# Query maxima in strides of four within a half, and their row written by two transfers

**Profile.** One profiled execution on the slowest core, in us unless ns is written; L12 is line 12 of the kernel. 1 busy time (PEld: TensorE's weight loads), 2 busy tenths in 40 slices (PEclk: granted clock), 3 DMA queues, 4 the chain that ended last, 5 costly groups with the idle time before them and its releaser, 6 DMA issues.

```text
span 1460.2 us, 25508 instructions
## 1 busy us (share of the span) xinstructions
PE 1384.1 (95%) x7289; PEld 517.5 (35%) x7289; DVE 1162.9 (80%) x1297; ACT 790.0 (54%) x1512; POOL 994.2 (68%) x501
## 2 busy tenths in 40 slices
PE   3698999999999999999999999999999999998876
PEld 1233333343434333343434333333433334342324
DVE  6786888888788888878788888878788888879544
ACT  3254555555555555555555555646555555555464
POOL 4479766868486676858586677858677686848641
PEclk9699999999999999999999999999999999999999
DMA  5412131220403122220313122130313122040002
GB/s 159 87 22 60 37 70 33 58 58 22 87 22 80 26 61 51 57 59 15 80 36 80 22 58 58 39 77 15 80 36 68 34 58 58 21 87 24 1 26 62
DMA packets 70209, 76.00 MB, mean 52 GB/s; under 512 B 27204, under 2 KB 36936, under 8 KB 69928
## 3 DMA queue, kind: packets, MB, share of 16 engines
q1 hardware_dynamic: 68736, 74.69, 22.8%
q10 hardware_dynamic: 1448, 1.00, 0.3%
HBM read 22.56 MB, written 2.36 MB: 17 GB/s over the span
## 4 chain that ended last, share of the span: by engine, by line
PE 47%; issue 23%; POOL 22%; DVE 5%; ACT 2%; DMA 1%; POOLq 1%; SPq 0%; ACTq 0%; DVEq 0%
PE O L389 16%; PE S L377 9%; POOL SA L677 9%; PE S L378 8%; PE M L398 5%; POOL T L653 5%; PE TILE L307 3%; PE TILE L331 3%; POOL STAGE L664 3%; POOL YR L656 2%; DVE MX L603 2%; ACT PF L512 1%; PE TILE L323 1%; PE TILE L313 1%; POOL WRAW L293 1%
## 5 line engine op out<-in xcount | busy, mean ns | idle before, releaser
L677 POOL TENSOR_TENSOR SA<-PF 128x1024 f32<-128x1024 f32 x256 | 663.2, 2598 | 369.1 <-DVE SUM L610 306.9
L512 ACT ACTIVATE PF<-S 128x512 f32<-128x512 f32 x1024 | 555.7, 596 | 457.2 <-PE S L378 455.6
L603 DVE TENSOR_REDUCE MX<-M 128x1 f32<-128x1024 f32 x508 | 597.7, 1218 | 179.6 <-PE M L398 179.5
L389 PE MATMUL O<-PF,V 128*64 128x512 f32 x2048 | 498.3, 608 | 0.0
L377 PE MATMUL S<-QK 128*128 128x512 f16 x1024 | 393.2, 384 | 4.7 <-ACT PF L512 3.2
L378 PE MATMUL S<-QK 128*128 128x512 f16 x1024 | 389.3, 380 | 0.0
L613 DVE TENSOR_TENSOR SUM<-SUM,SA 128x1024 f32<-128x1024 f32 x128 | 229.8, 1796 | 7.9 <-POOL SA L677 6.7
L389 PEld LDWEIGHTS O<-PF,V 128*64 128x64 f32 x2048 | 124.8, 136 | 249.5 <-issue 178.7
L377 PEld LDWEIGHTS S<-QK 128*128 128x128 f16 x1024 | 99.3, 97 | 250.8 <-ACT PF L512 108.0
L398 PE MATMUL M<-QK 64*128 64x512 f16 x1016 | 169.1, 410 | 16.2 <-DVE MX L603 8.5
L398 PEld LDWEIGHTS M<-QK 64*128 64x128 f16 x1016 | 53.0, 152 | 223.0 <-issue 210.5
(11 more groups left out here) (96 smaller groups left out, 742.2 us busy)
## 6 DMA issues: line engine op xcount, KB each, us to landing
QK<-STAGE SPq DMA_DIRECT2D x128, 256.0 KB, 3.9
QK<-STAGE SPq DMA_DIRECT2D x128, 128.0 KB, 3.1
RB<-den SPq DMA_DIRECT2D x128, 128.0 KB, 3.0
X<-in_L_attn_queries SPq DMA_DIRECT2D x4, 512.0 KB, 12.9
RT<-DS SPq DMA_DIRECT2D x128, 2.0 KB, 1.7
out<-X SPq DMA_DIRECT2D x8, 256.0 KB, 2.3
WRAW<-in_L_attn_Wkv SPq DMA_DIRECT2D x1, 1024.0 KB, 9.4
ROPE<-in_rope SPq DMA_DIRECT2D x1, 1024.0 KB, 12.5
```

Of the source, the lines that this page charges most:

```text
L389: mm = e.matmul(O[DH * z:DH * z + DH, :], V[:, h, kt * DH:(kt + 1) * DH], PF[:, t % SLOTS, z * HALF:(z + 1) * HALF], start=(kt == 0), stop ...
L512: e.activation(PF[:, t % SLOTS, z * HALF:(z + 1) * HALF], S[:, z * HALF:(z + 1) * HALF], ACT.Exp, scale=EXP_SCALE).then_inc(exped, 1)
L603: e.tensor_reduce(MX[:, place % 2, q:q + 1], bank, AX, ALU.max).then_inc(max_read, 1)
L677: e.tensor_tensor(SA[:, (t // 2) % 2, :], PF[:, t % SLOTS, :], PF[:, t % SLOTS + 1, :], ALU.add).then_inc(two_summed, 1)
```

**Starting point.**

| | before |
|---|---|
| median of 3 runs | 1461.45 us |
| profiled execution, its time / its span | 1461.96 us / 1460.2 us |
| TensorE busy | 1384.1 us (95%) |
| VectorE busy | 1162.9 us (80%) |
| GpSimd busy | 994.2 us (68%) |
| ScalarE busy | 790.0 us (54%) |
| mean granted TensorE clock | 0.985 |
| transfer of the maxima (64 of 2.0 KB): issue to landing, median | 1.9 us |
| its issue on the SyncE queue, median | 533 ns |

**Reference program.**

```python
x = x + _L0_attn_ref(_layernorm(x), Wq, Wkv, Wout, bout)
# within _L0_attn_ref, for each batch and head:
#   q, k = _rope(q), _rope(k)
#   sim = einsum('bhid,bhjd->bhij', q, k) * 64 ** -0.5
#   attn = softmax(sim)
#   out = einsum('bhij,bhjd->bhid', attn, v)     then @ Wout + bout
x = x + _L0_ffn_ref(_layernorm(x), U1, V1, b1, U2, V2, b2)
#   P = x @ U1; H = gelu(P @ V1 + b1); Q = H @ U2; Q @ V2 + b2
```

**Modification.** Unit q of a head took queries q, q+8, q+16, ... of all 1024. It now takes every fourth query of one half: half q // 4, starting at q % 4. Column q of the maxima then belongs to other queries, so the row is written by two transfers, one for each half: 128 partitions x 4 columns each instead of one of 128 x 8. The semaphore that counts them rises by 32 per head instead of 16.

```diff
+ROWS = 2 * 16
...
             if kt == 0:
-                e.wait_ge(max_row, 16 * (it.i * GH + h + 1))
+                e.wait_ge(max_row, ROWS * (it.i * GH + h + 1))
...
         def pe_unit(e, u, place, q, bank):
 
+            first = q // 4 * HALF + q % 4
+            queries = slice(first, first + HALF - q % 4, 4)
             for c in range(2):
                 rows, keys = slice(DH * c, DH * c + DH), slice(c * 512, (c + 1) * 512)
-                mm = e.matmul(bank[:, keys], QHH[rows, place, q:N:KT], (KHL, KMH)[c][rows, place, keys],
+                mm = e.matmul(bank[:, keys], QHH[rows, place, queries], (KHL, KMH)[c][rows, place, keys],
                               start=True, stop=True)
...
             e.wait_ge(max_read, KT * (head + 1))
-            wait(e, max_row, 16 * (head - 1))
+            wait(e, max_row, ROWS * (head - 1))
...
             wait(sp, scored, head * 16 - 48)
-            row = QML[0:1, place, :].rearrange("o (p t) -> o p t", t=KT)
-            sp.dma_start(row, MN[:, place % 2, :]).then_inc(max_row, 16)
+            for z in range(2):
+                row = QML[0:1, place, z * HALF:(z + 1) * HALF].rearrange("o (p t) -> o p t", t=4)
+                sp.dma_start(row, MN[:, place % 2, 4 * z:4 * z + 4]).then_inc(max_row, 16)
```

**Forecast.** The prediction took TensorE to bound the kernel: 250 pairs of units in the loop, each saving 54 ns, make 13.5 us and lead to 1448 us. It predicted 1448.5 us, range 1437 to 1462.

**After the run.** New time over old: 0.9969, so close to no change.

The kernel takes 1457.01 us (median of 20 runs) against 1462.13 us before (20 runs beside them); the ratio is 0.9969 with a 95% interval of 0.9962 to 0.9976. It is faster by about 0.3%, or 5 us, where 13 us had been forecast. One of the 20 runs after the change took 1487.73 us, at a granted clock of 0.934 against 0.979 to 0.985 in the others; the ratio leaves it out.

A forecast was written before the change was run, and what follows sets the result against it.

The forecast's parts named there:

- TensorE bounds the loop: In two stretches covering nearly one group, TensorE is busy 39.00 of 39.00 and 42.89 of 43.00 us; other engines idle.
- A pair is held back by one weight load: On TensorE, 0.15 us of a pair's 0.58 us is the second half's start waiting for one 152 ns load.
- The variant in which the load counts twice: In the units' matmuls, the load also delays the first half, so the saving doubles: 1434 us; no chance of its own.
- The step and not the 64 rows makes the load slow: In the units' weight load, the stride explains 152 ns against 98 ns contiguous; assumed, as no row separated the two.
- The variant without any change: In the units' weight load, the 64 rows make it slow, so nothing changes: 1461 us; chance of same 0.20.
- Two values in each 16 bytes bring the load near 98 ns: In the units' weight load, two f16 per 16 bytes save 54 ns per pair, 13.5 us over 250 pairs.
- What TensorE saves counts almost in full: In the loop, what the units cost on TensorE counts almost in full in the kernel's time: 13.5 us.
- The transfers are off the path: Transfers of the maxima land in 1.9 us, about three steps before their reader; another 0.53 us issue per head fits.

**Why the prediction was right in its direction and wrong in its size.**

**The cause of the outcome.** A unit's weight load reads its 128 query columns at a step of four f16 values instead of eight. It takes a median of 112 ns instead of 143 ns, a pair of units holds TensorE for 0.555 us instead of 0.586 us, and TensorE sets the pace. With the new units alone and the row written as before, the kernel took 1456.57 us against 1462.27 us; the whole change took 1457.01 us against 1462.13 us. With the two transfers alone it took 1462.49 us, the time of before. The gain is the load's.

**TensorE bounds the loop: right.** In a stretch of 82 us, nearly one group, it is busy for 81.9 us before and 81.8 us after, and every kernel with a shorter load was faster.

**A pair is held back by one weight load: right in the size, wrong in which load.** The prediction took the 0.15 us that a pair lasts beyond 0.43 us (two full matmuls of 512 columns) for one load, that of the second half of the rows. The two halves start 3 to 4 ns apart in every kernel, so no half waits alone. What varies is the distance from the first unit of a pair to the second, 0.274, 0.243, 0.227 and 0.226 us at steps of 8, 4, 2 and 1; the second unit starts 0.135 us after the first unit's loads end in each of them. Those loads took 140, 109, 93 and 92 ns and the pair 0.586, 0.555, 0.539 and 0.538 us: 31 ns less load went with 31 ns less pair, 48 ns less with 48 ns less. The other distance, from the second unit to the scores, is 0.312 us whatever the load. Of the 0.15 us, then, 0.06 us stood ahead of the second unit (0.274 against 0.21 us for a full matmul) and could go with the load; the other 0.10 us did not, and its cause stays open. The variant in which the load counts twice, 1434 us, did not come.

**The step and not the 64 rows makes the load slow: right.** Read without a step, the same 64 rows load in 93 ns. The variant without any change, 1461 us, rested on the rows.

**Two values in each 16 bytes bring the load near 98 ns: wrong, and this is the step that failed.** The term was 250 pairs times 54 ns (152 less 98 ns, means over all loads), 13.5 us. The mean load after the change is 118 ns and not 98 ns; by the medians it is 112 ns at a step of four, still 19 ns above the 93 ns that it has at steps of two and one. So each pair saved 31 ns, and 250 times 31 ns are 7.8 us. The mean of 152 ns also mixes the first unit's loads, 140 ns, with the second's, 163 ns, which ran beside matmuls and ended 0.07 us or more before that unit started: even contiguous queries saved 48 ns per pair and not 54. The Trainium skill, page "SBUF — State Buffer", section "Door 1: The DMA port swizzle", says that at least two accesses to each 16-byte line are needed for full bandwidth. The forecast took two for enough; for this load they were not, with 112 ns at two values in 16 bytes and 93 ns at four, and the measurement decides.

**What TensorE saves counts almost in full: too generous by about a quarter.** 16 pairs times 31 ns are 0.49 us per group, and a group became 0.36 us shorter (83.00 to 82.64 us). At three places of a group the scores wait for an exponential that ScalarE starts late: once it first copies a rotary part from GpSimd, twice the two halves of a head's output. What it copies comes from work that does not wait for the last one or two pairs of units, so their saving only makes TensorE wait longer. The three places give back 0.03, 0.03 and 0.06 us, what one, one and two pairs save. With contiguous queries they give back 0.05, 0.05 and 0.10 us, again one, one and two times 48 ns. So 12 of the 16 pairs count: 12 times 31 ns are 0.37 us, 12 times 48 ns are 0.58 us, and the groups became 0.36 and 0.57 us shorter. With 250 pairs in groups of 16, 0.36 us per group makes 5.6 us, and the medians differ by 5.1 us. This was read from the traces; no run took such a wait away.

**The transfers are off the path: right.** Each lands in 2.0 us (one landed in 1.9 us before), and alone they changed nothing measurable (ratio 1.0, 0.9992 to 1.0009).

In short, a shorter load on TensorE's path gave the gain, as forecast, but the load that counts was another one than the prediction named, and the size was off by (31 / 54) for the load and again by (0.36 / 0.49) for the waits: 13.5 us times both is 5.7 us.

**What to carry to other kernels.**

A strided read of weights can cost TensorE time even where loads overlap with matmuls: here each ns by which the load of the first of two small units got shorter came back (140 to 109 ns, and the pair 31 ns shorter), while the second unit's load, though longer (163 ns), ran beside matmuls and ended 0.07 us or more before it was needed. Why the first unit's load does not begin earlier, although the weight-load side has been idle for 0.81 us, no run shows. Ask for the load's duration at the very step that the change will use, not only at the two ends; with the ends alone (152 and 98 ns) the middle was taken for the good end. When the busiest engine gets a little faster, look for the places in each period where it already waits for others, and count how many of the shortened pieces lie beside the chain that it waits for: here 4 of 16 did, and saved nothing.

**What was not expected of the hardware.**

- The load of 128 f16 columns took 143 ns with one value in each 16 bytes, 112 ns with two, 93 ns with four and 93 ns with all eight. Only the last two are alike.
- Contiguous, the load of 64 rows (93 ns) was no slower than that of the 128 rows of the scores (96 ns, median).
- The granted clock fell at other places in one execution than in the other. Between 90 and 100 us it was 0.83 in the profiled execution after the change and 1.00 in that of before, with TensorE busy for 9.43 and 9.45 of 10 us, and for 8.80 and 8.88 of the 10 us ahead of them. Between 130 and 140 us it was 1.00 after and 0.83 before. The execution after the change entered the loop 1.5 us later. A profiled span can mislead on a change of 5 us; the period of a group did not.
- The two matmuls of a unit, on different halves of the rows, start 3 to 4 ns apart, and from one unit to the next it is 0.226 us with contiguous queries, little more than the 0.21 us of one full matmul.
